# Cross attention and a mixture of experts in float32: dense attention features, expert weights turned once and spread by products with a 0/1 matrix, part of the expert products on GpSimd

**Profiler page.** How to read it: one execution, slowest core, us unless ns; L and a number is a source line. 1 busy time by engine, 2 the same in 40 slices (tenths; PEclk the granted TensorE clock), 3 DMA queues, 4 the chain that set the end, 5 groups by cost and what they waited for, 6 DMA issues and landing times.

```text
span 152.5 us, 4161 instructions; the slowest of 8 cores (150.1 to 152.5 us)
## 1 busy us (share of the span) xinstructions
PE 139.1 (91%) x1724; PEld 94.1 (62%) x1724; DVE 85.5 (56%) x284; ACT 81.7 (54%) x137; POOL 10.4 (7%) x23
## 2 busy tenths in 40 slices
PE   5799959998999999999999899999999998969980
PEld 5686636765776775876865557665544545647750
DVE  1464960398551695297982057477338789856010
ACT  3005854875873967783758648384543838640000
POOL 7103000000000040000210000011000011000000
PEclk9999996999999999999999999999999999999999
DMA  5799999999999989989989600009999999800000
GB/s 56 180 289 347 333 322 282 307 333 310 314 320 312 287 258 236 310 302 308 314 219 284 239 8 2 4 0 293 278 284 326 316 313 348 332 3 0 4 4 26
DMA packets 7294, 34.32 MB, mean 225 GB/s; under 512 B 846, under 2 KB 3062, under 8 KB 5606
## 3 DMA queue, kind: packets, MB, share of 16 engines
q1 hardware_dynamic: 6982, 33.71, 72.0%
q10 hardware_dynamic: 288, 0.28, 0.7%
HBM read 33.93 MB, written 0.06 MB: 223 GB/s over the span
## 4 chain that ended last, share of the span: by engine, by line
PE 74%; DVE 11%; DMA 4%; ACT 4%; issue 3%; POOL 1%; ACTq 0%; DVEq 0%
PE PS L878 13%; PE PS L889 13%; PE PS L969 11%; PE PS L906 8%; PE PS L1160 7%; PE PS L923 7%; DMA wqT<-in_wq 4%; PE PS L932 4%; PE PS L1015 1%; PE PS L981 1%; PE PS L976 1%; PE PS L954 1%; DVE stats L604 1%; POOL rstd L309 1%; PE PS L1063 1%
## 5 line engine op out<-in xcount | busy, mean ns | idle before, releaser
L410 ACT ACTIVATE p_sb<-PS,sc_bias,sc_scale 125x896 f32<-125x896 f32 (+1 forms) x24 | 26.3, 1095 | 18.6 <-PE PS L906 18.6
L645 DVE TENSOR_SCALAR p_sb<-p_sb 125x896 f32<-125x896 f32 (+1 forms) x24 | 15.0, 625 | 30.2 <-ACT p_sb L410 30.1
L889 PE MATMUL PS<-wv_raw,ctx_tail 128*125 128x256 f32 (+1 forms) x96 | 25.1, 396 | 1.3 <-DVE ctx_tail L639 1.3
L878 PE MATMUL PS<-ctx_tail,wk_raw 128*128 128x376 f32 x64 | 24.6, 512 | 0.5 <-ACT room_v L400 0.5
L969 PE MATMUL PS<-w_slots,ownT 128*64 128x384 f32 x112 | 20.5, 496 | 0.8 <-ACT room_q L448 0.5
L889 PEld LDWEIGHTS PS<-wv_raw,ctx_tail 128*125 128x125 f32 (+1 forms) x96 | 16.8, 187 | 5.1 <-issue 1.5
L906 PE MATMUL PS<-q_bd,room_k 32*125 32x112 f32 (+1 forms) x384 | 16.9, 290 | 0.9 <-ACT room_k L391 0.7
L923 PEld LDWEIGHTS PS<-p_sb,room_v 125*32 125x32 f32 (+1 forms) x768 | 11.0, 110 | 9.9 <-issue 8.9
L385 ACT ACTIVATE room_h<-room_h 128x1124 f32<-128x1124 f32 x15 | 17.1, 1139 | 0.0
L878 PEld LDWEIGHTS PS<-ctx_tail,wk_raw 128*128 128x128 f32 x64 | 11.9, 198 | 6.3 <-ACT room_v L400 0.9
L923 PE MATMUL PS<-p_sb,room_v 125*32 125x56 f32 (+1 forms) x768 | 14.8, 216 | 0.4 <-issue 0.2
(11 more groups left out here) (147 smaller groups left out, 144.0 us busy)
## 6 DMA issues: line engine op xcount, KB each, us to landing
w_slots<-in_wgu SPq DMA_DIRECT2D x7, 1536.0 KB, 13.4
room_h<-in_ctx SPq DMA_DIRECT2D x8, 1124.0 KB, 9.7
w_slots<-in_wd SPq DMA_DIRECT2D x4, 1536.0 KB, 17.2
ctx_tail<-in_ctx SPq DMA_DIRECT2D x8, 376.0 KB, 8.2
room_h<-in_wgu SPq DMA_DIRECT2D x1, 1536.0 KB, 9.2
pack<-in_pack SPq DMA_DIRECT2D x1, 1424.5 KB, 18.2
x_sb<-in_x SPq DMA_DIRECT2D x1, 336.0 KB, 8.0
wqT<-in_wq ACTq DMA_DIRECT2D x1, 256.0 KB, 6.5
```

The source lines that it names most:

```text
L410: nc.scalar.activation(p_sb[0:r, n % 2].rearrange("p (g x) -> p g x", g=NG4), PS[0:r, S_BANK:S_BANK + GR, 0:KH * PAIR], ACT.Exp, bias=sc_b ...
L645: nc.vector.tensor_scalar(p, p, EXP_MIN, EXP_MAX, ALU.max, ALU.min).then_inc(s.p_ready, 1)
L878: ins = mm(PS[:, K_BANK[j], 0:TAIL], wk_raw[:, k, js], ctx_tail[:, w % TAILS, k, 0:TAIL], start=(k == 0), stop=(k == KH - 1))
L889: ins = mm(PS[0:rows[c], K_BANK[half], c % 2 * H:(c % 2 + 1) * H], ctx_tail[:, w % TAILS, k, keys], wv_raw[:, k], start=(k == 0), stop=(k ...
```

**Starting point.**

| what | value |
|---|---|
| time, median of 3 runs | 153.63 us (153.28 to 155.17) |
| profiled execution | 154.25 us |
| span of its slowest core | 152.5 us (cores 150.1 to 152.5) |
| PE busy | 139.1 us, 91% |
| DVE busy | 85.5 us, 56% |
| ACT busy | 81.7 us, 54% |
| POOL busy | 10.4 us, 7% |
| chain that ended last | PE 74%, DVE 11%, DMA 4%, ACT 4%, issue 3% |
| output projection of a tile, line 932 | 32 instructions, 7.7 us |

**Computes.**

```python
x = x + _L0_xattn_ref(_layernorm(x), ctx_2048, mask, ...)   # x: (8, 56, 256), ctx: (8, 1500, 256)
x = x + _L0_ffn_ref(_layernorm(x), ...)
...
# attention: 16 heads of 16 features
ctx = jnp.einsum('bhst,bhtd->bhsd', probs, v)
ctx = ctx.transpose(0, 2, 1, 3).reshape(B, S, H)
delta = _nan_clean(ctx @ Wo.T + bo)
...
# feed forward: 64 experts of 96 features, 6 of them chosen for a token, at most CAP tokens for an expert
router_logits = x @ gate_w
topk_w, topk_ids = _grouped_topk(router_logits, bias)
...
h = jax.nn.silu(jnp.einsum('ech,ehf->ecf', buf, w_gate)) * jnp.einsum('ech,ehf->ecf', buf, w_up)
out = jnp.einsum('ecf,efh->ech', h, w_down)
...
shared = jax.nn.silu(x @ ws_gate) * (x @ ws_up) @ ws_down
```

**Modification.**

1. Attention features are dense: `v_sb` holds a pair of heads as [even features, ones, ones, odd features], even and odd heads add up in two halves of the bank, and VectorE puts both into one dense `ctxT` of two groups of 128 rows. The output projection and the bias product take two products in place of four. VectorE does two products and a predicated copy in place of one product.
2. The products of the shared expert and of jobs 3 and 4 are done on GpSimd (`hidden_shared`, `hidden_middle`).
3. In the tail the logits of the last tile stand ahead of the turn of job 5, ScalarE copies the turned tokens ahead of the hidden turns, and the three stages of the last routing follow one another without `hidden_late(7)` between them.
4. The token weights are turned once (`wtokT`, 64 x 56), the positions are counted turned as well, and products with a 0/1 matrix of experts (`expert_rows`, made on GpSimd) spread them over the rows. These products and the turns of jobs 6 and 7 are set into the down projection.

```diff
+            def hidden_shared(s):
+                pool.wait_ge(s.silu_ready, 2)
+                nc.gpsimd.tensor_tensor(sh_gu[:, 0], sh_gu[:, 0], sh_gu[:, 1], ALU.mult).then_inc(s.sh_ready, 1)
+
+            def hidden_middle(s):
+                pool.wait_ge(s.silu_ready, 3)
+                nc.gpsimd.tensor_tensor(h[:, FIRST:EARLY], h[:, FIRST:EARLY], up_raw[:, FIRST:EARLY], ALU.mult).then_inc(s.mid_ready, 1)
...
+            step(nc.gpsimd.memset(expert_rows[:], 0.0))
+            for half in range(2):
+                ins = nc.gpsimd.affine_select(out=expert_rows[:], in_=expert_rows[:], compare_op=ALU.not_equal, fill=1.0, base=-half * E // 2,
+                                              pattern=[[-GE, JOBS], [-1, GE], [0, FS]], channel_multiplier=1)
...
             for t in range(NT):
+                if t == NT - 1:
+                    hidden_shared(s)
+                    hidden_middle(s)
                 inverse_roots(s, t, t + 1, 3 + 2 * t)
                 inverse_roots(s, t, t + 1, 4 + 2 * t)
...
-                for j in range(FIRST - 1):
+                tokens_turned(NT - 1)
+                for j in range(FIRST):
                     hidden_turned(j)
-                tokens_turned(NT - 1)
-                hidden_turned(2)
-                hidden_turned(5)
                 exp_logits(NT - 1)
...
-                for j in (3, 4, 6, 7):
+                for j in (5, 3, 4, 6, 7):
                     hidden_turned(j)
-                act.wait_ge(s.weights_ready, 1)
-                for i in range(2):
-                    jobs = slice(i * JOBS // 2, (i + 1) * JOBS // 2)
-                    experts = slice(E // 2 + i * E // 4, E // 2 + (i + 1) * E // 4)
-                    nc.scalar.copy(w_rep[OWN:OWN + S, jobs].rearrange("p g e f -> p (g e) f"),
-                                   wtok[:, experts].unsqueeze(2).to_broadcast([S, E // 4, FS])).then_inc(s.rep_high, 1)
...
-                    o = PS[:, O_BANK, 0:NG4 * S]
-                    step(nc.vector.transpose(den_T[:].rearrange("p b x -> p (b x)"), o))
-                    step(nc.vector.reciprocal(rden_T[:], den_T[:, :, HD]))
...
+                    step(nc.vector.transpose(den_T[:], PS[:, O_BANK, 0:2 * OW]))
+                    sums = den_T[:, HD:2 * OW - HD].rearrange("p (o x) -> p o x", o=2)[:, :, 0:OW - HD:32]
+                    step(nc.vector.reciprocal(rden_T[:].rearrange("p (o x) -> p o x", o=2), sums))
+                    step(nc.vector.transpose(rden[:].rearrange("p o (b x) -> p (o b) x", x=32),
+                                             rden_T[:].unsqueeze(2).to_broadcast([128, 2 * OW // 32, 32])))
+                    nc.vector.tensor_tensor(ctx_odd[:], weighed(1), factor(1), ALU.mult)
+                    step(nc.vector.tensor_tensor(ctxT[:, :, cols], weighed(0), factor(0), ALU.mult))
+                    nc.vector.copy_predicated(ctxT[:, :, cols], odd_rows.to_broadcast([128, KH, S]), ctx_odd[:]).then_inc(s.ctx_ready, 1)
...
-                dve.wait_ge(s.silu_ready, 3)
-                hidden_early(slice(FIRST, EARLY))
-                hidden_shared()
-                route(last, 0)
-                route(last, 1)
+                for stage in range(3):
+                    route(last, stage)
                 hidden_late(7)
-                route(last, 2)
                 dve.wait_ge(s.pos_psum, 1)
-                step(nc.vector.tensor_scalar(room_left[:], PS[0:S, M_BANK, 0:E], CAP - 0.5, None, ALU.is_lt))
-                nc.vector.tensor_tensor(wtok[:], wtok[:], room_left[:], ALU.mult).then_inc(s.weights_ready, 1)
...
+                for half in range(2):
+                    experts = slice(half * E // 2, (half + 1) * E // 2)
+                    nc.vector.scalar_tensor_tensor(out=w_apart[experts, half, 0:S], in0=PS[experts, M_BANK, 0:S], scalar=CAP - 0.5,
+                                                   in1=wtokT[experts], op0=ALU.is_lt, op1=ALU.mult).then_inc(s.weights_ready, 1)
...
-                    for g in range(NG4):
-                        ins = mm(PS[0:TT, M_BANK, 0:H], ctxT[:, g, t % 2 * TT:(t % 2 + 1) * TT], wo4[:, g], start=(g == 0), stop=(g == NG4 - 1))
+                    for k in range(KH):
+                        ins = mm(PS[0:TT, M_BANK, 0:H], ctxT[:, k, t % 2 * TT:(t % 2 + 1) * TT], wo[:, k], start=(k == 0), stop=(k == KH - 1))
...
                 turn_hidden(2)
+                pe.wait_ge(s.xnT_ready, NT)
+                logits(last)
+                pe.wait_ge(s.h_ready, HIDDEN_ORDER[5])
+                gate_up(7, 0)
+                gate_up(7, 1)
...
+                positions(range(last))
                 pe.wait_ge(s.hT_saved, 1)
                 turn_hidden(5)
-                pe.wait_ge(s.xnT_ready, NT)
-                logits(last)
-                gate_up(7, 0)
-                gate_up(7, 1)
-                pe.wait_ge(s.hT_saved, 3)
+                pe.wait_ge(s.hT_saved, 2)
                 turn_hidden(3)
+                positions((last,)).then_inc(s.pos_psum, 1)
                 turn_hidden(4)
-                turn_hidden(6)
-                bank_next(s.weights_ready, 1)
-                stay_awake(4, M_BANK)
...
+                def spread_weights(i):
+                    for g in range(2):
+                        ins = mm(PS[:, WT_BANKS[i], g * 128:(g + 1) * 128], expert_rows[:, 2 * i + g].rearrange("p e f -> p (e f)"),
+                                 w_apart[:].rearrange("p v t -> p (v t)"), start=True, stop=True)
                     ins.then_inc(s.wT_psum, 1)
...
+                pe.wait_ge(s.weights_ready, 2)
+                spread_weights(0)
+                pe.wait_ge(s.hT_saved, TURN_ORDER.index(5) + 1)
+                spread_weights(1)
+                turn_hidden(6)
+                pe.wait_ge(s.sh_ready, 1)
+                mm(PS[0:OWN, DOWN_BANK, 0:H], sh_gu[:, 0], sd_sb, start=True, stop=False, skip_group_check=True)
+                for j in range(2):
+                    down(j)
+                pe.wait_ge(s.hT_saved, TURN_ORDER.index(3) + 1)
+                spread_weights(2)
+                pe.wait_ge(s.h_ready, HIDDEN_ORDER[7])
+                spread_weights(3)
+                turn_hidden(7)
+                for j in range(2, JOBS):
+                    ins = down(j)
```

More of the change, by code:

```diff
@@ L29 @@
 PW = NH * S
+OW = 128
 TOK = B * S
@@ L56 @@
 JOB_BANKS = ((7, 7), (7, 7), (7, 4), (4, 5), (4, 5), (0, 1), (2, 3), (0, 1))
-TURN_BANKS = (6, 4, 5, 4, 5, 6, 2, 0)
+TURN_BANKS = (6, 4, 5, 4, 2, 6, 3, 0)
 TURN_ORDER = (0, 1, 2, 5, 3, 4, 6, 7)
-HIDDEN_ORDER = {0: 1, 1: 1, 2: 1, 5: 2, 6: 3, 3: 4, 4: 4, 7: 5}
-WT_BANKS = (6, 7)
+HIDDEN_ORDER = {0: 1, 1: 1, 2: 1, 5: 2, 6: 3, 7: 4}
+WEIGHED_ORDER = (1, 2, 3, 3, 4, 4, 5, 5)
+WT_BANKS = (7, 6, 4, 1)
 DOWN_BANK = 5
-EARLY_IN = 2 * KH + 2 + 1 + NG4 + B * CH
-PACK = 3 * H + E + 1 + KH * E + 2 * KH * F + H + NT * S + NG4 * H
+EARLY_IN = 2 * KH + 2 + 1 + KH + B * CH
+PACK = 3 * H + E + 1 + KH * E + 2 * KH * F + H + NT * S + KH * H
 class Signals:
@@ L86, in __init__ @@
         self.gu_psum, self.gu_saved, self.silu_ready = one("gu_psum"), one("gu_saved"), one("silu_ready")
+        self.wtok_ready, self.wtokT_psum, self.wtokT_ready = one("wtok_ready"), one("wtokT_psum"), one("wtokT_ready")
+        self.mid_ready = one("mid_ready")
         self.sh_ready, self.h_ready, self.hT_psum, self.hT_saved = one("sh_ready"), one("h_ready"), one("hT_psum"), one("hT_saved")
-        self.rep_low, self.rep_high, self.wT_psum, self.hw_ready = one("rep_low"), one("rep_high"), one("wT_psum"), one("hw_ready")
+        self.wT_psum, self.hw_ready = one("wT_psum"), one("hw_ready")
         self.y_psum, self.y_half, self.y_ready = one("y_psum"), one("y_half"), one("y_ready")
@@ L111, in build @@
         head_mask = early[:, 2 * KH:2 * KH + 2]
+        odd_rows = early[:, 2 * KH + 1:2 * KH + 2].bitcast(I32).unsqueeze(2)
         count = early[:, 2 * KH + 2:2 * KH + 3]
-        bv4 = early[:, 2 * KH + 3:2 * KH + 3 + NG4]
+        bv_sb = early[:, 2 * KH + 3:2 * KH + 3 + KH]
         tail_mask = early[:, EARLY_IN - B * CH:].bitcast(I32)
@@ L162, in build @@
         ctx_head = room_h[:, 0:HEADS * KH * HEAD].rearrange("p (b k t) -> p b k t", b=HEADS, k=KH)
-        room_k = sb("room_k", [128, max(2 * KH * CW, JOBS * 128)])
-        k_sb = room_k[:, 0:2 * KH * CW].rearrange("p (b j t) -> p b j t", b=2, j=KH)
-        w_rep = room_k[:, 0:JOBS * 128].rearrange("p (g e f) -> p g e f", g=JOBS, e=GE)
+        k_sb = sb("k_sb", [128, 2, KH, CW])
         room_v = sb("room_v", [128, max(2 * CH * NH * VW, JOBS * SUB * 128)])
         v_sb = room_v[:, 0:2 * CH * NH * VW].rearrange("p (b c h x) -> p b c h x", b=2, c=CH, h=NH)
+        v_pairs = room_v[:, 0:2 * CH * NH * VW].rearrange("p (b c a x) -> p b c a x", b=2, c=CH * NH // 2, a=4)
         hT = room_v[:, 0:JOBS * SUB * 128].rearrange("p (g s t) -> p g s t", g=JOBS, s=SUB)
         p_sb = sb("p_sb", [128, 2, PW])
[L170 to L173, removed]
+        den_T = sb("den_T", [128, 2 * OW])
```

(118 more changed lines are left out.)

28 lines of the change are left out of this document (11 added, 17 removed).

**Estimate beforehand.** TensorE was taken to bound the attention, with VectorE's last routing, weight spreading and down projection in the tail. 3.5 - 0.4 + 0.7 = 3.8 us, from 153.6 to about 150.0 us, range 148.7 to 152.0.

**After the run.** Change in run time: +2.0%.

The changed kernel takes 156.25 us (median of 4 runs, 155.61 to 157.61) against 153.51 us before (153.28 to 155.17). The ratio is 1.0195 with a 95% interval of 1.0109 to 1.0281: 2.7 us slower, where 3.6 us faster was forecast. The ratios of this document compare only executions in which neither half of the chip (cores 0 to 3, 4 to 7) ran over 1% longer than the other at a lower clock, while the times are medians of all executions.

A forecast was written before the change was run, and what follows sets the result against it.

The forecast's parts named there:

- Half of the instructions of the bias product and of three output projections leave, 3.5 us: Attention chain on TensorE: bias product and first three projections go from eight instructions each to four, about 3.5 us leave.
- VectorE's longer attention outputs give 0.4 us of that back: Attention on VectorE: wider transposes and one operation split into three; TensorE hides this except near 57 us, 0.4 us back.
- The one wait that the prediction named: Near 57 us in the attention, where TensorE already waited for VectorE: 0.4 us come back there.
- The down projection starts 1.8 us earlier in the tail: Tail: expert product, products keeping TensorE busy and turns of copied weights leave; down projection starts 1.8 us earlier.
- The inserts lengthen it by 1.1 us: Down projection: most of sixteen spreading instructions and two turns return inside it, so it lasts 1.1 us longer.
- The expert product leaves VectorE, 0.95 us ahead of the routing: Tail: the expert product of 0.95 us leaves VectorE ahead of the routing, part of the 1.8 us earlier start.
- The rival that the prediction named: Tail: long 128x768 GpSimd product delays the last tile's inverse root, and longer attention outputs hold TensorE: 154.5 us.
- The instructions that keep TensorE busy leave, a gain: Tail: products that kept TensorE busy (1.06 us) leave ahead of the down projection, part of its 1.8 us earlier start.

**Why the prediction was wrong.**

**The main cause.** The change makes a 0/1 matrix on GpSimd, and its two affine selects (2.9 us) run at 16 us beside three VectorE operations that the start of the kernel waits for. These take 3.1 us in place of 1.05 us, TensorE stands idle meanwhile and comes back at 1.2 GHz, and the turn of the normalised rest of x that follows starts 3.1 us late (27.3 us in place of 24.2, mean of the cores). With the same instructions moved to near 22 us, where VectorE is idle, the kernel took 152.96 us and not 156.25; with them alone added to the kernel before, that took 157.28 us and not 153.38. The prediction put this term at nothing without a reason: it passed over the making of the matrix, and saw GpSimd as a risk only in the tail. That is 3.3 of the 6.3 us between forecast and measurement (3.6 us faster, 2.7 us slower).

The Trainium skill, "SBUF — State Buffer", section "Who interferes with whom", says that VectorE and GpSimd share a pair of SBUF ports, which whoever comes first keeps for its whole instruction, and that a `tensor_scalar` on VectorE can want that pair. By that rule the operation waits for the select to end. The traces agree: of the three `TENSOR_SCALAR` of VectorE two end 0.14 to 0.15 us behind GpSimd's two selects and the third, with none beside it, takes 0.39 us; and in the tail a single one takes 1.74 us in place of 0.29 and ends 0.15 us behind GpSimd's product.

**Point by point.** The other 3 us lie in the steps behind the start. They are measured in the kernel with the matrix made later (152.96 us), so that the early loss is out, against the kernel before, each in one profiled execution.

- *Half of the instructions of the bias product and of three output projections leave, 3.5 us.* Right in size for each: 1.73 us became 0.86 and 0.87 us.
- *VectorE's longer attention outputs give 0.4 us of that back.* Too small. One attention output went from 1.51 us (56.40 to 57.91 us) to 1.98 us (58.10 to 60.08 us). On cores that nothing else disturbs, the stretch from the last turn of x near 23 us to the third projection took 67.8 us in place of 68.8: 1.0 us were gained, where the bias product and two projections should have given 2.6 less 0.4. (The means of all cores, 67.9 and 69.3 us, hold falls of the clock and pauses, more of them in the kernel before.) The one wait that the prediction named grew as forecast, from 0.19 to 0.64 us on core 0 (the kernel before, then with the matrix made later):

```profile
55.93 0.60 PE L923 MATMUL PS<-p_sb,room_v 125*32 125x56 f32 x32 [0.19 <-DVE ctxT L654]
...
54.72 0.60 PE L961 MATMUL PS<-p_sb,room_v 125*32 125x56 f32 x32 [0.64 <-DVE ctxT L694]
```

  But other waits for VectorE came up behind it, near the projection and routing of tile 1 above all, and TensorE's idle time in this stretch of core 0 went from 1.27 to 2.12 us. There the chain now runs through VectorE from the clip over the routing and the attention output to the addition that frees the bank, where before it ran through TensorE alone. Its lines in the changed kernel (start us, us, what):

```profile
66.87 0.63 DVE p_sb L674
...
69.16 0.46 DVE den_T L686
...
70.85 0.29 DVE ctxT L693
71.14 0.53 DVE p_sb L674
...
74.73 0.34 DVE raw L697
75.07 0.04 issue
75.11 0.89 PE PS L998 x8
```

  With the third projection's 0.87 us the attention gained 1.9 us, not 3.1. Waits account for 0.85 us of the 1.6 that are missing from the halved instructions; no run had the longer attention outputs alone, and the rest stays open.
- *The down projection starts 1.8 us earlier in the tail.* Mis-sized. From the last tile's logits to the shared expert's product, which stands at the head of the down projection, 8.85 us became 7.8 us on the cores without a fall: 1.1 us. The instructions that kept TensorE busy gave nothing (below).
- *The inserts lengthen it by 1.1 us.* Mis-sized. With the shared expert's product it went from 11.3 to 12.7 us, 1.45 us: the second half of the spreading, eight instructions of 1.16 us, and a turn of 0.55 us stand in it in full. So these two steps lost 0.4 us together, where 0.7 us were to be won.
- *The expert product leaves VectorE, 0.95 us ahead of the routing.* It did, but beside it the first cleaning operation of the last tile was held for 1.45 us, which is in series with everything behind it. The rival that the prediction named was a product on GpSimd so long that the last tile's inverse root behind it starts late. That didn't happen: the product ended before the inverse root was wanted, and it was VectorE that waited, not GpSimd. With the products put back on VectorE as well, the stretch from the last turn of x to the end of the down projection took 120.4 us in place of 121.4 on cores without a fall, so on such a core this step cost 1.0 us. Logits that no longer wait for a turn and for copies gave 0.8 us back (1.85 to 1.01 us from the new x to the logits), which the prediction had not counted.
- *The instructions that keep TensorE busy leave, a gain.* A wrong reading. They fill time in which TensorE has nothing to do: without them it waits 0.85 us for VectorE ahead of the last position product. The changed kernel got away with it in the down projection, which took 12.7 us on all its cores, but two of its eight cores had a fall in the last gate and up products (5.0 us from the logits to their end in place of 3.3), behind 1.7 us of idle time. How much it can cost shows with the matrix made later and the products back on VectorE: 154.96 us without such instructions, 151.53 us with eight of them.

On a core without a fall the sum without the early loss is -1.9 + 1.45 - 0.8 - 1.1 + 1.45, about -0.9 us, in place of -3.8 us. The spans of all executions on one chip agree: the median core took 149.3 us with the matrix made later and 150.1 us in the kernel before. In the measured time, that of the slowest core, only 0.4 us are left (152.96 against 153.38 us). Falls of the clock fit the rest: with the matrix made later the mean clock was under 0.984 on 17 of 72 cores (nine executions), and in the kernel before on none of 104 (thirteen executions). But no run took these falls away with the products left on GpSimd, so this last part is argued, not shown.

**What to carry to other kernels.**

- "Off the critical path on GpSimd" is a statement about an instant. Before a GpSimd instruction of microseconds is added, look in the timeline at what VectorE does in that very stretch; a wait that sends it to where VectorE is idle was worth 3.3 us here.
- Before unread matmuls are removed, see whether they stand in idle time. On eight cores with the slowest as the metric, a fall of the clock that hits some cores by chance can be paid in every execution; eight such instructions, 1.06 us, were worth 3.4 us here.
- An insert into a TensorE stream that bounds the end is counted in full, by its rows. And a stretch is compared between the same two instructions: one that has moved across its edge shows as a gain on one side and a loss on the other.

**What the runs showed of the hardware that was not expected.**

- Three GpSimd instructions of 4.1 us in all, read by nobody, cost a kernel 3.9 us of 153.4: 2.1 us by holding VectorE. The rest is put down to TensorE's lower clock behind it, at which four products took 2.05 us in place of 1.10; this split is read from the traces.
- Identical cores with the same 1.25 and 1.27 us of idle time parted: one kept 1.00, the other fell to 0.50 for about 6 us.
- GpSimd's product of 128x768 took 1.82 us where VectorE's takes 0.95 us; the one of 96x64, 0.21 us on VectorE, took 1.34 us on GpSimd while a VectorE product with two inputs in SBUF ran (122.32 to 123.66 against 122.13 to 123.49 us). The same section of "SBUF — State Buffer" in the Trainium skill says that such a product keeps out a GpSimd instruction that reads SBUF; the ends, 0.17 us apart, agree.
- On three cores of the changed kernel TensorE paused for 0.70 to 1.41 us near 56 us in the middle of 32 equal instructions, with nothing in the trace that it waited for; the kernel before has such pauses of 0.75 us and 0.42 us on one core each, elsewhere. The longest, 1.41 us, is on the slowest core of the profiled execution. What they are stays open.
